# A Mamba and mixture-of-experts block: statistics moved to ScalarE, a norm and the scatters moved in the order of work, and the loop over expert tiles written out

**Trace summary.** The page is one execution under the profiler, slowest core; times in us unless marked ns, Lnnn a source line. Parts: engine busy times, 40 slices in busy tenths (PEclk is TensorE's granted clock), DMA queues, the critical chain, the costliest instruction groups (busy, mean ns, idle before and its releaser), DMA issues.

```text
span 939.5 us, 9660 instructions
## 1 busy us (share of the span) xinstructions
PE 745.1 (79%) x2503; PEld 377.2 (40%) x2504; DVE 715.1 (76%) x895; ACT 477.0 (51%) x851; POOL 403.6 (43%) x275
## 2 busy tenths in 40 slices
PE   4647679788977977998897889788775748989891
PEld 2423234443434443443444434343332425555550
DVE  4399999899999989989998899899936324444445
ACT  4565657647665674776477376654432212222220
POOL 2044554447446544744654475367430232232321
PEclk9569889799999989998898999899997769999996
DMA  8233553324424343542533343344562011111106
GB/s 215 66 111 104 132 127 85 108 89 132 112 82 133 107 114 91 136 114 80 135 99 106 87 132 107 89 135 128 158 204 103 15 45 34 34 34 34 34 23 187
DMA packets 69942, 95.34 MB, mean 101 GB/s; under 512 B 7104, under 2 KB 30992, under 8 KB 69904
## 3 DMA queue, kind: packets, MB, share of 16 engines
q1 hardware_dynamic: 67344, 89.63, 35.3%
q0 software_dynamic: 2560, 5.27, 1.6%
HBM read 84.63 MB, written 10.25 MB: 101 GB/s over the span
## 4 chain that ended last, share of the span: by engine, by line
PE 56%; DVE 23%; ACT 9%; issue 7%; DMA 2%; POOL 1%; SPq 1%; DVEq 0%; POOLq 0%; ACTq 0%
PE bank L604 12%; PE bank L683 11%; DVE hs L1299 9%; PE bank L771 8%; DVE bx L1290 6%; PE bank L785 5%; PE bank L563 3%; PE bank L619 3%; ACT da L986 2%; PE bx L778 2%; PE bank L571 2%; ACT tmp_c L849 1%; PE bank L593 1%; PE bank L669 1%; SPq L298 1%
## 5 line engine op out<-in xcount | busy, mean ns | idle before, releaser
L458 POOL TENSOR_TENSOR hc<-hs,bcs 128x1024 f32<-128x1024 f32 x128 | 301.1, 2352 | 343.3 <-DVE bx L1290 330.1
L1299 DVE TENSOR_TENSOR_SCAN hs<-da,bx 128x1024 f32<-128x1024 f32 x128 | 292.4, 2284 | 3.0
L683 PE MATMUL bank<-hc,ident 128*128 128x512 f32 x512 | 245.9, 612 | 34.3 <-POOL hc L458 34.2
L986 ACT ACTIVATE da<-dt,neg_a 128x510 f32<-128x510 f32 x256 | 163.6, 707 | 7.3 <-DVE dt L1194 3.6
L683 PEld LDWEIGHTS bank<-hc,ident 128*128 128x128 f32 x512 | 96.6, 196 | 164.5 <-issue 109.7
L1290 DVE TENSOR_TENSOR bx<-keep,bcs 128x1024 f32<-128x1024 f32 x128 | 157.3, 1229 | 5.3
L504 POOL DMA_INDIRECT ys_rows<-hs,row_idx x40 | 39.0, 975 | 110.7 <-ACT number L1066 85.6
L943 ACT ACTIVATE act_c<-bank 128x512 f32<-128x512 f32 x64 | 38.1, 596 | 91.6 <-PE bank L604 91.4
L1404 DVE COPY da<-bx 128x512 f32<-128x512 f32 x40 | 27.7, 692 | 56.7 <-PE bx L778 56.6
L1065 ACT ACTIVATE hs<-bx 128x128 f32<-128x128 f32 x40 | 11.1, 278 | 111.4 <-PE bx L767 111.4
L468 POOL DMA_INDIRECT xs_rows<-h_tok,slot x32 | 41.5, 1298 | 51.9 <-DVE slot L1265 46.1
(11 more groups left out here) (209 smaller groups left out, 1017.1 us busy)
## 6 DMA issues: line engine op xcount, KB each, us to landing
bcs<-bc_rows SPq DMA_DIRECT2D x128, 512.0 KB, 4.7
a_or_experts<-in_L_ffn_W SPq DMA_DIRECT2D x16, 256.0 KB, 5.9
hs<-xs_rows SPq DMA_DIRECT2D x40, 64.5 KB, 1.8
x_all<-in_L_attn_hidden_states SPq DMA_DIRECT2D x8, 256.0 KB, 5.2
bcs<-in_L_ffn_W SPq DMA_DIRECT2D x8, 256.0 KB, 6.0
keep<-ys_rows SPq DMA_DIRECT2D x8, 256.0 KB, 4.6
out<-x_all SPq DMA_DIRECT2D x8, 256.0 KB, 3.6
sh_rows<-sh_stage SPq DMA_DIRECT2D x7, 256.0 KB, 5.0
```

Of the source, the lines that this page charges most:

```text
L458: pool.tensor_tensor(hc[:, n % RING_P], hs[:, n % RING_H], bcs[:, n % RING_C, 1].unsqueeze(1).broadcast_to([P, H, GT]), ALU.mult)\
L683: last = mm(Y[h][:, :], ident[:, :], hc[:, n % RING_P, h, :], start=False, stop=(n == NS - 1))
L986: last = f(da[:, n % RING_A, h, :, 1:S], dt[:, q, h, :].rearrange("p (b t) -> p b t", b=GB)[:, :, 1:S], ACT.Exp, scale=neg_a[:, h, n:n + 1])
L1299: dve.tensor_tensor_scan(hs[:, n % RING_H].rearrange("p h t -> p (h t)"), da[:, n % RING_A].rearrange("p h b t -> p (h b t)"), bx[:, :], 0 ...
```

**Timings so far.**

| | before |
|---|---|
| median of 3 runs | 940.69 us (939.88 to 943.26) |
| the profiled execution, and its span | 941.29 us, 939.5 us |
| TensorE busy | 745.1 us, 79% |
| VectorE busy | 715.1 us, 76% |
| ScalarE busy | 477.0 us, 51% |
| GpSimd busy | 403.6 us, 43% |
| chain that ended last | TensorE 56%, VectorE 23%, ScalarE 9%, issue 7% |

**Reference program.**

```python
h = _layernorm(x) * (1 + ca) + sa                # x: (16, 256, 128); the modulation is per batch row
x = x + ga * mamba_and_dense_ffn(h)              # rms norm, in_proj, conv, silu, dt/B/C, scan, gate, out_proj;
                                                 # then rms norm and silu(gate) * up, down (512 wide)
h = _layernorm(x) * (1 + cb) + sb
shared = geglu(h, w1s, w2s, w3s)
idx = argmax(h @ Wg)                             # 8 experts, one for each token
x = x + gb * (shared + geglu(h, W1[idx], W2[idx], W3[idx]))

# the scan: 256 channels, 16 states, 256 steps
hstate = hstate * exp(dt_t * A) + (dt_t * x_t) * B_t
y_t = einsum('bdn,bn->bd', hstate, C_t)
```

**Patch.** ScalarE works out the mean and variance of a group's input from the second group on, with two passes that accumulate, and the shift of that norm. The modulation's columns are read where they are, without two copies. The second norm's sum and statistics on VectorE go from step 10 to behind the scan of step 9, and TensorE's transpose that feeds them goes ahead of another one. GpSimd's scatters go from steps 2 to 5 of the group after next to steps 12, 15 and 0; the filler rows are made ahead of the last scatters, and the tails' indices and the tables of tiles in steps 13 and 14 of the last part. The expert loop is written out, with 39 tiles.

```diff
-TILES = NT + NE
+TILES = (B * S + NE * (P - 1)) // P
...
-        def turns(eng, step):
-
-            with eng.Fori(0, TILES // U - 1) as i:
-                for r in range(U):
-                    step(after(i, r), (i, r), after(*after(i, r)))
...
+        def turns(step):
+
+            for k in range(1, TILES):
+                step(k, k - 1, k + 1 if k < LAST else None)
... GpSimd
-                    if g >= 2 and 2 <= n < 2 + TG:
-                        c_scatter(g - 2, (n - 2,))
+                    if has_c and n == 12:
+                        c_scatter(g - 1, (0, 1))
+                    elif has_c and n == 15:
+                        c_scatter(g - 1, (2,))
+                    elif g >= 2 and n == 0:
+                        c_scatter(g - 2, (3,))
...
-            c_scatter(G - 2)
-            c_scatter(G - 1)
+            c_scatter(G - 2, (3,))
             pool.wait_ge(s["nsum_done"], G * NS)
             pool.memset(blank, 0.0).then_inc(s["pool_setup"], 1)
...
+            c_scatter(G - 1)
             pool.wait_ge(s["tail_idx"], 1)
... TensorE
-                    a(a_dtbc_t), total(2), c(c_ogt)
+                    c(c_ogt), a(a_dtbc_t), total(2)
...
+            def e_step(k, before, behind):
                 if behind is not None:
-                    e_transpose(*behind)
...
+                    e_transpose(behind)
+                pe.wait_ge(s["ext"], k + 1)
+                e_up(k, e_w1, UP1, "up1_ps", "gelu_done", expert[k])
+                if behind is not None:
+                    expert[behind] = expert_of(behind)
                 if before is not None:
+                    e_prod_t(before)
+                e_up(k, e_w2, UP2, "up2_ps", "prod_done", expert[k])
                 if before is not None:
-                    e_down(*before, e_before)
+                    e_down(before, expert[before])
... ScalarE
+            def a_stats(j):
+
+                act.wait_ge(s["x_rest_in"], 16 * (G - 1))
+                for t in range(TG):
+                    last = f(xn[:, t, :], x_all[:, j * TG + t, :], ACT.Copy, scale=-1.0 / D, accum_out=mv_a[:, 0, t:t + 1])
+                link_a(last)
+                for t in range(TG):
+                    last = f(xn[:, t, :], x_all[:, j * TG + t, :], ACT.Square, bias=mv_a[:, 0, t:t + 1],
+                             accum_out=mv_a[:, 1, t:t + 1])
+                link_a(last)
+
+            def a_shift(j):
+
+                act.wait_ge(s["a_rstd"], j + 1)
+                for t in range(TG):
+                    last = f(mv_a[:, 2, t:t + 1], mv_a[:, 0, t:t + 1], ACT.Copy, scale=rstd_a[:, t:t + 1])
+                last.then_inc(s["a_shift"], 1)
...
                 if n == 0:
                     da(2)
+                    if ja > 0:
+                        a(a_stats), a(a_rstd), a(a_shift)
+                    else:
+                        a(a_rstd)
                 elif n == 1:
-                    a(a_rstd), da(3)
+                    da(3), a(normalised, xn, mv_a, rstd_a, "a", "a_xn")
...
                 elif n == 10:
-                    a(a_soft_parts), a(a_soft), da(12), c(c_rstd)
+                    da(12), c(c_rstd), a(a_soft_parts), c(normalised, n2, mv_c, rstd_c, "c", "c_n2")
                 elif n == 11:
-                    c(normalised, n2, mv_c, rstd_c, "c", "c_n2"), c(c_h2t), c(c_h2tok), da(13), da(14)
+                    a(a_soft_exp), c(c_h2t), a(a_soft_ln), c(c_h2tok), da(13), da(14)
... VectorE
-                dve.tensor_copy(c_mod[:, :, :], mods[:, :, bass.ds(GB * j, GB)])
...
-                elif n == 10:
-                    c(c_x2)
                 elif n in (13, 14):
+                    if n == 13 and not has_scan:
+                        c(c_slots)
                     c(c_expert_product, 2 * (n - 13))
...
-                if n == 0:
+                if n == 0 and ja == 0:
                     a(a_stats)
                 elif n == 1:
-                    c(c_y, qa), a(shift, mv_a, rstd_a, "a")
+                    c(c_y, qa)
+                    if ja == 0:
+                        a(shift, mv_a, rstd_a, "a")
...
+                elif n == 9:
+                    c(c_x2), c(c_stats)
                 elif n == 10:
-                    c(c_stats), c(shift, mv_c, rstd_c, "c")
+                    c(shift, mv_c, rstd_c, "c")
...
             for n in range(NS):
                 steps(n, G, 0, False, False, True)
+                if n == 13:
+                    link(dve.tensor_scalar(tail_f[:, :], base[:, :], pid[:, :], None, ALU.add))
+                    dve.tensor_copy(tail[:, :], tail_f[:, :]).then_inc(s["tail_idx"], 1)
+                elif n == 14:
+                    tables()
```

More of the change, by code:

```diff
@@ L45 @@
 WEIGHTS = 16 * 21
-POOL_SETUP, DVE_SETUP = 21, 20
-IDENT, MODS_A, GATES = 2, 3, 10
-A_LINKS, C_LINKS = 5, 8
+POOL_SETUP, DVE_SETUP = 21, 19
+IDENT, MODS_A, GATES = 2, 2, 9
 EXP_LN = "natural_log_exp_and_others"
@@ L271, in groups @@
                 body(g, g % 2, g < G - 1, g > 0)
-        LAST = (TILES // U - 1, U - 1)
-        def after(i, r):
-            return (i, r + 1) if r + 1 < U else (i + 1, 0)
-        def turns(eng, step):
-            with eng.Fori(0, TILES // U - 1) as i:
-                for r in range(U):
-                    step(after(i, r), (i, r), after(*after(i, r)))
-            last = TILES // U - 1
-            for r in range(U - 1):
-                step((last, r + 1), (last, r), (last, r + 2) if r + 2 < U else None)
+        LAST = TILES - 1
+        def turns(step):
+            for k in range(1, TILES):
+                step(k, k - 1, k + 1 if k < LAST else None)
         def wait_bc(eng, g, n):
@@ L382, in _, with load_tile @@
             sp.wait_ge(s["zeros_out"], 16)
[L384 to L395, removed]
+            def load_tile(k):
+                row = sp.value_load(row_tab[0:1, k:k + 1], min_val=0, max_val=SPARE + (NE - 1) * P)
+                positive(sp, s["xt_read"], k - U + 1)
+                positive(sp, s["numbered"], k - U + 1)
+                sp.dma_start(xt[:, k % U, :], xs_rows[bass.ds(row, P), :]).then_inc(s[f"xt_in{k % U}"], 16)
+            for k in range(TILES):
+                load_tile(k)
             for r in range(2):
-                sp.wait_ge(s[f"ys_out{r}"], 16 * (TILES // 2))
+                sp.wait_ge(s[f"ys_out{r}"], 16 * ((TILES + 1 - r) // 2))
             sp.wait_ge(s["base_ready"], G)
@@ L491, in _, with store @@
                                         in_=blank[:, e, :], in_offset=None).then_inc(s["tails_out"], 16)
-            def store(i, r):
-                stored, made = now(pool, 16 * (U // 2 * i + r // 2)), now(pool, U * i + r + 1)
-                b = r % 2
+            def store(k):
+                b = k % 2
                 apart(pool)
-                positive(pool, s[f"ys_out{b}"], stored)
-                pool.wait_ge(s["numbered"], made)
-                pool.tensor_copy(row_idx[:, b:b + 1], number[:, bass.ds(U * i + r, 1)]).then_inc(s["row_idx"], 1)
+                positive(pool, s[f"ys_out{b}"], 16 * (k // 2))
+                pool.wait_ge(s["numbered"], k + 1)
+                pool.tensor_copy(row_idx[:, b:b + 1], number[:, k:k + 1]).then_inc(s["row_idx"], 1)
                 apart(pool)
-                pool.wait_ge(s["row_idx"], made)
-                pool.wait_ge(s["yo"], made)
+                pool.wait_ge(s["row_idx"], k + 1)
+                pool.wait_ge(s["yo"], k + 1)
                 pool.indirect_dma_start(out=ys_rows, out_offset=bass.IndirectOffsetOnAxis(ap=row_idx[:, b:b + 1], axis=0),
                                         in_=yo[:, b, :], in_offset=None).then_inc(s[f"ys_out{b}"], 16)
[L507 to L511, removed]
+            for k in range(TILES):
+                store(k)
         @block.tensor
@@ L762, in _, with e_transpose @@
             UP1, UP2 = bank[3:5], bank[5:7]
[L764 to L771, removed]
+            def e_transpose(k):
+                pe.wait_ge(s[f"xt_in{k % U}"], 16 * (k // U) + 16)
+                positive(pe, s["ext"], k)
+                pe.transpose(XT_B[:, 0:P], xt[:, k % U, 0:D], ident[:, :]).then_inc(s["xt_read"], 1)
@@ L772, in e_up, with e_prod_t @@
+            def e_up(k, w, banks, done, freed, e):
+                positive(pe, s[freed], k - 1)
+                mm(banks[k % 2][:, :], ext[:, k % 2, :], w[:, bass.ds(e, 1), :].rearrange("p o f -> p (o f)"),
                    start=True, stop=True).then_inc(s[done], 1)
-            def e_prod_t(i, r):
-                pe.wait_ge(s["prod_done"], U * i + r + 1)
-                positive(pe, s["prodt"], U * i + r)
+            def e_prod_t(k):
+                pe.wait_ge(s["prod_done"], k + 1)
+                positive(pe, s["prodt"], k)
@@ L777, in e_prod_t, with e_down @@
                 for f in range(FC):
-                    last = pe.transpose(PT_B[:, f * P:(f + 1) * P], pe_[:, r % 2, f * P:(f + 1) * P], ident[:, :])
```

(147 more changed lines are left out.)

74 lines of the change are left out of this document (16 added, 58 removed).

**Estimate beforehand.** It took VectorE to set the pace in the scan groups; savings of 28 + 6 + 15 + 3.4, about 52 us, bring 940.7 to 888 us, 8 times in 10 between 872 and 906.

**After the run.** The edit saved 7.0% of the run time.

The changed kernel takes 876.08 us (median of four runs, 870.63 to 879.16); the kernel before took 941.49 us beside it. The ratio is 0.9301 (95% interval 0.9277 to 0.9325), 65.4 us less. The profiled execution of the changed kernel is the fastest of the four (870.63 us, span 868.9 us), so differences between the two traces add up to 70.6 us, some 5 us more than the medians.

A forecast was written before the change was run, and what follows sets the result against it.

The forecast's parts named there:

- 28 us in the scan groups: Scan groups: VectorE's statistics, wait, copies and shift save about 4.9 us a group, 34 us in seven, counted as 28.
- 6 between the groups and the expert tiles: Between groups and expert tiles: earlier indices and fill start the tails 5 to 6 us sooner; 6 us counted.
- 15 for the ends of the loop's turns: Expert stage: writing out the loop removes nine turn ends, some 1.5 to 1.8 us each; 15 us.
- 3.4 for the fortieth tile: Expert stage: doing without the fortieth tile saves 3.4 us.
- The wait for the scale: Scan groups: VectorE's 2.99 us wait for the second norm's scale goes, with a whole scan step put ahead of it.
- the discount for TensorE: Scan groups: 34 us counted as 28, as TensorE is busy some 85% and in some groups on the chain.
- The statistics on ScalarE: Scan groups: VectorE's 1.67 us a group for the next input's statistics goes into ScalarE's idle 6.31 us.
- The rival that I named: Low-clocked TensorE holds the groups' length and straight-line tiles take 4.96 us each: near 971 us; slower given 0.02.

**Why the prediction was right in its range, and where a step failed.**

The prediction was 888 us, between 872 and 906; the kernel took 876.08 us. Direction and range hold, but the gain was 65.4 us where the sum says 52: the width of the range covered the difference. The sum had four terms: 28 us in the scan groups, 6 between the groups and the expert tiles, 15 for the ends of the loop's turns, and 3.4 for the fortieth tile.

**The main cause.** The largest part of the 65.4 us comes from the second norm's new place. With that place alone undone, the changed kernel takes 907.96 us, 31.9 us more. Before, VectorE worked out the statistics behind one scan step and then stood for 2.9 to 3.0 us in six groups, since ScalarE had its softplus functions ahead of the scale. TensorE, which needs the normed rows, was idle for 3.94 us in the same six groups, and its granted clock fell: 0.59 of full from 340 to 348 us in the kernel before. With the old place put back it was 0.54 in the 8 us behind such a wait, mostly the lower of the two levels (1.2 GHz), and VectorE waited again, 0.8 to 1.0 us for the router's logits in six groups and, in four, 2.3 to 2.5 us for the shared expert's product. With four matmuls of constants put in TensorE's wait, 3.60 us of work that nothing uses, the clock stayed at full (1.00), VectorE's wait for the scale was the same 2.92 us, and the kernel took 888.82 us. So of the 31.9 us, 19.1 hang on the clock, and the other 12.7 (888.82 less 876.08) on the rest of the wait. The Trainium skill's page "TensorE: Matmul & The Clock Gate", section "HAM oscillation — how this bites in real kernels", says that waits between bursts of matmuls let each burst begin at half the clock; the 0.54 behind the wait, and the 1.00 once the wait was filled, agree.

**The groups: the step that failed.** I reckoned 34 us from VectorE's rows (1.67 us of statistics, 2.99 us of wait, two copies and a shift, seven times) and took 6 off because TensorE is busy for some 85% of a group and lies on the chain in some. The traces give 42.0 us: VectorE's work fell by 15.3 and its idle time by 26.7. The wait for the scale was counted once too often, as it is 3 us in six groups and 0.6 in the seventh, some 18 us and not 21. What the sum left out is VectorE's later waits for TensorE, and the discount for TensorE had the wrong sign. TensorE was on the chain where its clock was low: two groups before took 85.8 and 86.0 us at a clock of 0.89 and 0.90, their neighbours 81.3 to 82.1 us at 0.94 to 0.98; after, the six whole groups took 76.0 to 77.7 us at 0.98 to 1.00. Behind the norm's wait, with the norm put back, four matmuls took 3.51 us that take 1.88 at full clock; a busy share read without the clock doesn't tell the room that is left.

**The statistics on ScalarE.** Predicted as 1.67 us in seven groups, 11.7 us; put back on VectorE, with its shift, they cost 10.8 us (886.83 us). ScalarE's gap held the work, as read from its 6.31 us of idle time before.

**The scatters: not in the sum.** I gave GpSimd's scatters of the scan groups no term. Put back in their old steps they cost 8.6 us (884.70 us). VectorE's weighting of the input norm then starts under a late product of GpSimd and takes 1.59 to 1.77 us in five groups, where it takes 0.84; the kernel before has the same in four groups. With the scatters put back it ends 0.55 us behind the product in one such group (369.59 against 369.04 us), and 0.56 us behind it in a group of the changed kernel (286.98 against 286.42), where it starts later under the product. The Trainium skill's page "SBUF — State Buffer", section "SBUF: two separate sides", says that an operation of VectorE with two inputs in SBUF can be locked out by one of GpSimd that reads SBUF; this operation has two such inputs, and these ends agree. The five longer operations make some 3.9 us; how the rest of the 8.6 us arises is open.

**Between the groups and the tiles.** Estimated as 6 us, all from the fill and the indices; 9.25 in the traces. The first scatter of the last part before and after:

```profile
740.42 0.96 POOL L468 DMA_INDIRECT xs_rows<-h_tok,slot  x1 [46.06 <-DVE slot L1265]
...
692.12 0.98 POOL L453 DMA_INDIRECT xs_rows<-h_tok,slot  x1 [41.77 <-DVE slot L1265]
```

From the last scatter's end to the first tail there were 4.03 us and are 0.31, so the fill and the indices give 3.7. The other 5.6 us come ahead of the scatters, which start 53.5 us behind the last scan before and 47.9 after. The sum had no term for that: in the diff VectorE works out the last part's slots ahead of two products of the shared expert and no longer behind them, and from the expert choice to the first scatter it takes 3.7 us less; the choice itself comes 1.9 us sooner, for a reason that stays open. That the total lay near the estimate was luck. The gain is as large with the second norm put back (67.7 us from the last scan's end to the first tile's transpose) or the first norm's statistics put back (67.4 us), against 67.25 with the whole change and 76.5 before. These shares are read from the two traces; none of the parts was run apart.

**The expert tiles.** Predicted 15 us for nine loop ends and 3.4 for a tile, 18.4 together; on the kernel before, written-out tiles alone gave 17.8 us (923.91 us), with the tiles 3.42 to 3.43 us apart from the fourth on. The 1.36 us of issue at a turn's end are gone. The Trainium skill's page "Runtime: NRT & Kernel Launch", section "Instruction fetch mechanics", says that a taken branch to a target outside the fetched pages stalls the fetch; no run here shows that this is what the 1.36 us were.

**The rival that I named** was TensorE holding the groups' length, with straight-line tiles issued at 4.96 us each and an end near 971 us. Its 3.9 us for a tile of the loop were 3.77 in the trace (147.1 us for 39 steps). Neither half came: tiles are 3.43 us apart, and the groups became shorter by more than VectorE's own share. TensorE at a low clock did hold some groups before, but the change took away a wait that lowered the clock.

The parts don't add up to the whole. Norm 31.9, statistics 10.8, scatters 8.6 and tiles 17.8 us by medians, with 9.25 us between the groups and the tiles from the traces, make 78.3 against 65.4. In part this is because the norm's old place costs more in the changed kernel than it did before: with it put back VectorE is idle for 53.1 us in the groups, where it was for 48.1 before. Its later wait of over 2 us then came in four of the groups; before, one of 1.8 to 2.0 us came in two. That accounts for some 5 of the 13 us; the rest is open. Which part of the norm's move does it, VectorE's earlier step, TensorE's earlier transpose or ScalarE's order with the scale ahead of the softplus, was not run apart.

**What to carry to other kernels.**

When an engine that sets the pace waits for a small result, look at what TensorE does in that wait and at its granted clock behind it: the wait's price can be more than its own length, here 31.9 us for seven waits that add up to some 18. Read TensorE's busy share beside its clock before taking it as a bound. Work of GpSimd that hinders nobody by the list of waits can still lengthen VectorE's operations (here from 0.84 to 1.59 us), which shows in their durations, not in their waits.

**What the runs showed of the hardware that was not expected.**

Work that nothing uses made the kernel with the second norm put back faster: four matmuls of 128x512 ahead of the norm's transposes in each of seven groups took 19.1 us off (907.96 to 888.82 us), and eight, 7.03 us long in place of 3.60, took nothing off (910.55 us). The changed kernel still has such a place. At a group's start, behind the same idle time of 2.51 us, a sum of four matmuls takes 1.99 us in one group and 2.99 in the next:

```profile
266.60 1.99 PE L668 MATMUL bank<-hc,ident 128*128 128x512 f32 x4 [2.51 <-POOL hc L443]
...
342.76 2.99 PE L668 MATMUL bank<-hc,ident 128*128 128x512 f32 x4 [2.51 <-POOL hc L443]
```

The clock was 1.00 from 266 to 274 us and 0.79 from 342 to 350, where VectorE then waited 1.89 us for the last sum; that group took 77.66 us, and the ones beside it 76.16 and 75.98. Such a wait came in two groups of the profiled execution. The four runs of the changed kernel go the same way: 870.63, 874.22, 877.93 and 879.16 us at mean clocks of 0.951, 0.938, 0.938 and 0.934.
